# Moving the row of maxima in one transfer per batch in a segmented cross-attention

**Profiler page.** How to read it: one execution, slowest core, us unless ns; L and a number is a source line. 1 busy time by engine, 2 the same in 40 slices (tenths; PEclk the granted TensorE clock), 3 DMA queues, 4 the chain that set the end, 5 groups by cost and what they waited for, 6 DMA issues and landing times.

```text
span 232.0 us, 5088 instructions; the slowest of 8 cores (226.0 to 232.0 us)
## 1 busy us (share of the span) xinstructions
PE 195.3 (84%) x1887; PEld 152.0 (66%) x1887; DVE 154.1 (66%) x279; ACT 114.3 (49%) x279; POOL 117.2 (51%) x174
## 2 busy tenths in 40 slices
PE   0296999975987788598899799999899989998984
PEld 0195799964966386385676586786686857565554
DVE  2789454268047755355968767998798758688742
ACT  2032542251127549646874964876834947341220
POOL 2035655444507616577465677457741643465542
PEclk9999799999599979979999999999999999999999
DMA  5999885889946925946939456637532150514212
GB/s 122 264 301 291 273 202 166 171 230 212 251 137 161 283 65 141 239 84 175 208 86 236 118 162 175 140 113 196 124 99 83 30 173 11 166 25 150 88 61 113
DMA packets 33617, 36.68 MB, mean 158 GB/s; under 512 B 4156, under 2 KB 30484, under 8 KB 33592
## 3 DMA queue, kind: packets, MB, share of 16 engines
q1 hardware_dynamic: 32207, 34.93, 57.6%
q10 hardware_dynamic: 1385, 1.41, 1.8%
HBM read 15.87 MB, written 3.85 MB: 85 GB/s over the span
## 4 chain that ended last, share of the span: by engine, by line
PE 54%; DVE 13%; DMA 10%; SPq 10%; issue 5%; ACT 4%; POOL 2%; ACTq 0%; POOLq 0%; DVEq 0%
PE r_ps L746 7%; PE a_ps L635 6%; DMA q_stack<-q_part 6%; PE t_ps L695 5%; PE r_ps L674 5%; PE t_ps L682 5%; DVE m_sb L998 4%; PE b_ps L662 4%; SPq L511 4%; SPq L499 4%; PE q_ps L612 3%; DMA wk_land<-in_wk 3%; PE a_ps L746 2%; PE q_ps L616 2%; PE q_ps L710 2%
## 5 line engine op out<-in xcount | busy, mean ns | idle before, releaser
L998 DVE TENSOR_REDUCE m_sb<-a_ps 128x8 f32<-128x616 f32 x80 | 46.2, 619 | 28.4 <-PE a_ps L635 28.2
L1012 DVE TENSOR_TENSOR p_sb<-r_ps,p_sb 120x512 f32<-120x512 f32 x80 | 52.3, 682 | 13.2 <-PE r_ps L674 12.8
L860 ACT ACTIVATE p_sb<-b_ps 120x512 f32<-120x512 f32 x80 | 44.7, 598 | 8.3 <-PE b_ps L662 7.7
L635 PE MATMUL a_ps<-k_stack,q_stack 96*128 96x120 bf16 x320 | 24.5, 221 | 9.6 <-DVE m_sb L1001 6.0
L674 PE MATMUL r_ps<-inv_stack,bcast_sb 96*120 96x256 bf16 x160 | 30.6, 281 | 2.2 <-DVE p_sb L1012 1.9
L662 PE MATMUL b_ps<-q_stack,k_stack 108*120 108x256 bf16 x160 | 28.5, 280 | 4.0 <-ACT p_sb L860 3.2
L1113 POOL TENSOR_TENSOR q_rest<-q_rest,q_part 128x256 f32<-128x256 f32 x24 | 17.4, 724 | 24.0 <-ACT q_rest L836 24.0
L635 PEld LDWEIGHTS a_ps<-k_stack,q_stack 96*128 96x128 bf16 x320 | 18.6, 100 | 15.6 <-DVE m_sb L1001 9.2
L674 PEld LDWEIGHTS r_ps<-inv_stack,bcast_sb 96*120 96x120 bf16 x160 | 17.1, 132 | 11.2 <-issue 5.4
L662 PEld LDWEIGHTS b_ps<-q_stack,k_stack 108*120 108x120 bf16 x160 | 17.8, 134 | 9.3 <-ACT p_sb L860 7.8
L612 PE MATMUL q_ps<-x_hi,wq_hi 128*128 128x256 f32 x66 | 19.8, 327 | 3.8 <-DVE wq_lo L1054 1.9
(11 more groups left out here) (142 smaller groups left out, 389.7 us busy)
## 6 DMA issues: line engine op xcount, KB each, us to landing
q_stack<-q_part SPq DMA_DIRECT2D x48, 192.0 KB, 3.7
k_stack<-k_blk SPq DMA_DIRECT2D x46, 90.0 KB, 2.7
x_sb<-in_x_t SPq DMA_DIRECT2D x8, 384.0 KB, 4.6
xres<-in_x SPq DMA_DIRECT2D x8, 320.0 KB, 3.4
out<-xres SPq DMA_DIRECT2D x8, 320.0 KB, 2.6
inv_stack<-inv_part SPq DMA_DIRECT2D x24, 64.0 KB, 2.2
q_stack<-m_t SPq DMA_DIRECT2D x24, 48.0 KB
v_rows<-v_raw ACTq DMA_DIRECT2D x6, 160.0 KB, 2.7
```

What stands on the lines that cost most here:

```text
L635: last = nc.tensor.matmul(a_ps[:, bank, j * NKEY:(j + 1) * NKEY], q_stack[0:NROW, i, at, half * P:(half + 1) * P], k_stack[0:NROW, i, at, ...
L860: nc.scalar.activation(p_sb[:, b % PB, 2 * u:2 * u + 2, :], score_bank(PAIRS * b + u), ACT.Exp, scale=SCALE).then_inc(exp_done, 1)
L998: nc.vector.tensor_reduce(dst(first, first + 1), src[:, :, :, at:at + n], AX.X, ALU.max)
L1012: nc.vector.tensor_tensor(both, norm_bank(PAIRS * b + u), both, ALU.mult).then_inc(p_done, 1)
```

**Starting point.**

- time, median of 3 runs: 232.85 us (232.27 to 233.76)
- time of the profiled execution: 233.95 us
- its span, slowest core (6): 232.0 us
- spans of the 8 cores: 226.0 to 232.0 us
- granted TensorE clock, by core: 0.962 to 0.992
- TensorE matmul busy: 195.3 us, 84%
- VectorE busy: 154.1 us, 66%
- ScalarE busy: 114.3 us, 49%
- GpSimd busy: 117.2 us, 51%
- queue q1 (all issues of SP): 32207 packets, 34.93 MB, 57.6% of 16 engines' span

**Reference program.**

```
q = heads(x @ to_q_w)                      # x: (64, 256, 320), 20 heads of 16
for each segment s of the 120 context rows: (0:77), (77:81), (81:85), (85:120)
    k, v = heads(ctx[s] @ to_k_w[s]), heads(ctx[s] @ to_v_w[s])   # ctx: (64, 120, 512)
    h += softmax(q @ k.T * 16**-0.5) @ v   # a softmax of its own for each segment
out = h @ to_out_w + to_out_b + x
```

**Patch.** The three transfers of one batch, one for each group of 8 heads, become one that covers all 24 slots. The source is read as 96 partitions of 3 x 256 values, the destination as 12 partitions of 24 x 256. Each semaphore now receives 16 for a batch where it received 48, and the two waits on it follow.

```diff
             def stack_maxima(b, _):
                 i = b % R
                 sp.wait_ge(mt_copied, b + 1)
-                for c in range(NC):
-                    sp.dma_start(q_stack[NROW:, i, c:SLOTS:NC, :], m_t[:, c, :]).then_inc(m_in[i], 16)
+                sp.dma_start(q_stack[NROW:, i, :, :], m_t[:, :, :]).then_inc(m_in[i], 16)
...
-                    pe.wait_ge(m_in[i], 48 * (b // R + 1))
+                    pe.wait_ge(m_in[i], 16 * (b // R + 1))
...
-                    act.wait_ge(m_in[(b - 1) % R], 48 * ((b - 1) // R + 1))
+                    act.wait_ge(m_in[(b - 1) % R], 16 * ((b - 1) // R + 1))
```

**Forecast.** The prediction took TensorE's fixed order of work, with short waits for stacked operands, as the bound. From 232.85 us it took 0.3 us for queries and 0.7 us for the last batch's first pair: 231.9 us, range 230.5 to 233.3.

**Effect.** New time over old: 0.9942, so faster.

With the change the kernel took 232.38 us (median of 23 runs) against 233.78 us (23 runs of the kernel before, timed beside them); the ratio is 0.9942, 95% interval 0.9918 to 0.9965. In the runs of the kernel before that is 0.0058 x 233.78 = 1.36 us less, between 0.8 and 1.9 us. The forecast was 1.0 us less, a ratio of 0.9957. A few executions of either kernel have one die slower at a lower granted clock (one of the changed kernel took 249.69 us); the ratio leaves them out, the medians do not. The profiled execution after took 232.14 us; its slowest core is 3, with a span of 230.2 us.

The account below looks back on a forecast made before the run.

Parts of the forecast that it names:

- The queue gets 1.85 us per batch: SP queue: one maxima transfer holds it 0.63 us instead of 2.48 us, freeing 1.85 us per batch, 14.8 us over eight.
- the 0.63 us borrowed: SP queue: time per issue of the query transfer, whose six issues take 3.77 us, assumed for the new maxima transfer.
- Nearly all of that is off the path: SP queue: of 14.8 us freed over eight batches, only two places can pass something on, 0.3 and 0.7 us.
- The wait of 2.49 us for queries at 97.62 us: TensorE at 97.62 us: the 2.49 us wait stays, as the queue was idle between those maxima and the keys.
- The queries come 0.3 us earlier: After the issues at 150.42 us: late query parts let the queue start queries only about 0.36 us earlier, counted as 0.3.
- The first pair of the last batch waits for its maxima, and 0.7 us of that goes: TensorE at 187.18 us: the 0.71 us wait is for maxima; one transfer lands near 186.4 us, saving 0.7 us.
- The landing was taken as 3.7 us from the issue: Last batch's maxima: landing time taken from the query transfer, so issue at 182.72 us lands near 186.4 us.
- One landing later than the last of three could cost 234.5 us: Several batches' first scores: the 144 KB transfer lands 1.5 us later, delaying others, giving 234.5 us; no separate chance given.
- The sum: Whole kernel: 232.85 us less 0.3 us at the queries and 0.7 us at the last batch's first pair, 231.85 us.

**Why the prediction was right.**

The main cause of the gain: TensorE, which runs a fixed order, stood for the maxima of the last batch ahead of their first use (the first pair of that batch's second score products), and one transfer lets them land before it needs them or nearly so; the freed time of the SP queue, from the other seven batches, adds about as much again. That wait fell from 0.69 to 0.10 us on average over the cores. With the last batch alone changed the kernel was 0.56 +- 0.13 us shorter at equal clock (spans of single cores fitted against their mean granted clock, one standard error), with the other seven alone 0.43 +- 0.15 us, and with all eight 1.14 +- 0.08 us. Of the 0.43 us, 0.15 us is again the last batch, whose transfers start earlier; the rest is of the size of the shorter wait for queries near 165 us, which scatters too much to show it.

- **"The queue gets 1.85 us per batch", the one transfer taken to hold it as long as a query transfer does: mis-sized.** One issue of the maxima took 0.83 us, not the 0.63 us borrowed, so 2.48 - 0.83 = 1.65 us. It was one third of what three took; the source rows (96) and destination rows (12) had not changed, only the piece. The borrowed transfer had other row counts (128 and 16).
- **"Nearly all of that is off the path": held.** 13.2 us of queue time went, and 1.36 us came out. The wait of 2.49 us for queries at 97.62 us, which was said to stay, stayed: 1.8 to 3.1 us on the eight cores after, 1.9 to 2.7 us before.
- **"The queries come 0.3 us earlier": right in kind, its size within the scatter.** The mean wait for the queries near 165 us went from 0.90 to 0.43 and 0.39 us in two executions of the changed kernel, and to 0.48 us where only the last batch kept three transfers. In a run that changed only the last batch, whose queue ahead of this place was untouched, it was 0.58 us. So anything from 0.1 to 0.5 us can be read from it, and no closer.
- **"The first pair of the last batch waits for its maxima, and 0.7 us of that goes": the cause held, the size was a little high.** Taking that idle time, which had no named releaser, as the tail of a transfer was the step that mattered, and changing only that transfer confirmed it. The landing was taken as 3.7 us from the issue. On cores 1, 3, 5 and 7 that was too short: the pair came 4.06 to 4.19 us after the issue and, in all but one case, had still waited. On the other four the maxima were there by 3.9 us, when TensorE came free. The wait was also shortened by the issue starting earlier, 0.83 instead of 0.99 us after the copy, as the issue of the inverse ahead of it came sooner. The wait lost 0.6 us and the stage 0.52 us.
- **"One landing later than the last of three could cost 234.5 us": not met.** A large transfer does need longer than a small one: the last 4-byte packet of the third small transfer ends about 3.5 - 1.67 = 1.8 us after its own issue, that of the large one 2.4 us after it on four cores and 3.2 us on the other four. But from the first issue that is 3.5 us before against 2.4 and 3.2 us after, so in the last batch the maxima land 0.3 to 1.1 us sooner, not 1.5 us later. In early batches something of that rival may show: 0.22 and 1.25 us of waiting for maxima near 71 us on two cores after, 0.63 us on one before; that is too few to tell.
- **The sum.** 0.3 + 0.7 = 1.0 us was forecast; 1.36 us (0.8 to 1.9) was measured in time, 1.14 us at equal clock. The small remainder is not attributed. The time itself, 232.38 us, lies 0.5 us above the forecast of 231.9 us because the kernel before took 233.78 us beside it and not the 232.85 us that the forecast started from.

That the gain came mainly from fewer, longer pieces is excluded: by their number the last batch alone would have given an eighth of the 1.14 us, 0.14 us, and the other seven 1.0 us, where 0.56 +- 0.13 and 0.43 +- 0.15 us were measured. Nor do long pieces give a gain by themselves: in three transfers of 32 rows to 4 they made the kernel 3.5% slower, and with three small transfers behind them to hold the queue it took as long as before (ratio 1.0018), though these add packets of their own. In the Trainium skill, "DMA: Bandwidth & Descriptors", section "Issuing engines are not separate DMA queues", the time to initiate a transfer is called usually small relative to the transfer itself. In these traces it is 0.83 us against 2.4 to 3.3 us from the start of the issue to the transfer's last packet, a quarter to a third. Cutting the maxima into six transfers per batch in place of three, which doubles their issues and halves their pieces, cost 7.5%.

**What to carry to other kernels.**

An idle stretch without a named releaser, right ahead of a use of a transferred tile, is worth timing against that tile's last issue: here it was most of what could be predicted. When transfers are joined or cut, keep the row counts of both sides and look at issue and landing apart, since joining moves time from the first to the second, and cutting rows can lengthen the landing more than it shortens the issue. A queue whose relief brings little can still cost much when it is loaded further: 13.2 us less of it gave 1.36 us, 19.7 us more took 17.5 us. A dose the other way shows that.

**What the runs showed of the hardware.**

- The issue time of a transfer on the SP queue differed with its row counts and hardly with its bytes: about 0.8 us for 96 rows to 12, with pieces of 256, 512 or 1,536 bytes; 0.6 us for 128 rows to 16 (pieces of 1,536 bytes); 2.04 / 3 = 0.68 us for 32 rows to 4.
- Three transfers of 48 KB from 32 rows to 4 let TensorE go on 6.84 us after the first issue, one of 144 KB from 96 rows to 12 after 4.09 us.
- The last 4-byte packet of a transfer ended 0.8 to 1.0 us before the product that waited for it started. With the one large transfer it ended 2.4 to 2.5 us after the issue on the even cores and 3.2 to 3.3 us after it on the odd ones, in both profiled executions of the changed kernel; why is not shown.
- A stand of TensorE of 3.10 us was followed by a mean granted clock of 0.55 over 3.7 us; one of 0.66 us at the same place by 1.00. In the fit of spans against clock a core's span grew by about 1.35 us for each 0.0075 of mean clock, more than the whole change is worth, so cores of equal clock are the ones to compare.
